# A four-layer attention and expert kernel: gather per block of 512 rows, output bias per tile, loads spread in the first attention, and a new order in the router

**Trace summary.** The page is one execution under the profiler, slowest core; times in us unless marked ns, Lnnn a source line. Parts: engine busy times, 40 slices in busy tenths (PEclk is TensorE's granted clock), DMA queues, the critical chain, the costliest instruction groups (busy, mean ns, idle before and its releaser), DMA issues. The chain is left out here.

```text
span 1416.6 us, 19028 instructions
## 1 busy us (share of the span) xinstructions
PE 1125.1 (79%) x6706; PEld 383.0 (27%) x6708; DVE 838.4 (59%) x1251; ACT 802.4 (57%) x1299; POOL 287.2 (20%) x360
## 2 busy tenths in 40 slices
PE   6675888888354633688898999999988899988887
PEld 4452121211333511222332223323221122222212
DVE  3545776763460335567778887697414566666654
ACT  3541576767010111154575675676777888887685
POOL 3100001100332140122233241253250101105100
PEclk9887899989686966587999999999998999999998
DMA  7864234421504514242432233222009909060550
GB/s 218 245 204 100 63 95 104 107 75 43 179 32 128 159 27 152 80 117 52 113 87 63 56 82 71 58 58 47 16 19 208 189 13 220 21 134 1 134 127 16
DMA packets 109271, 138.63 MB, mean 98 GB/s; under 512 B 27765, under 2 KB 91294, under 8 KB 104950
## 3 DMA queue, kind: packets, MB, share of 16 engines
q1 hardware_dynamic: 102070, 122.87, 34.4%
q0 software_dynamic: 7104, 14.53, 4.1%
HBM read 99.24 MB, written 40.51 MB: 99 GB/s over the span
## 5 line engine op out<-in xcount | busy, mean ns | idle before, releaser
L1864 ACT ACTIVATE t_prob<-t_s 128x512 f32<-128x512 f32 (+4 forms) x848 | 419.4, 564 | 209.4 <-PE t_s L1987 206.6
L1912 DVE TENSOR_REDUCE t_part_max<-t_m 128x2 f32<-128x1024 f32 (+3 forms) x448 | 440.4, 1031 | 148.4 <-PE t_m L2045 99.3
L2211 ACT ACTIVATE x_hm<-x_pu,x_b 128x1024 f32<-128x1024 f32 x256 | 271.3, 1111 | 59.7 <-PE x_pu L2264 59.7
L2005 PE MATMUL t_o<-t_prob,t_vo 128*32 128x512 f32 (+4 forms) x1696 | 216.7, 584 | 8.1 <-ACT t_prob L1864 4.2
L2264 PE MATMUL x_pu<-x_h,x_w 32*128 32x512 f32 x1024 | 150.7, 659 | 30.1 <-ACT x_hm L2211 26.6
L1987 PE MATMUL t_s<-q,k 98*128 98x512 bf16 (+8 forms) x592 | 170.6, 373 | 4.4 <-ACT t_prob L1864 4.1
L2236 DVE SCALAR_TENSOR_TENSOR x_we<-x_pe,x_b,x_wb 128x512 f32<-128x512 f32 x120 | 89.9, 749 | 114.0 <-PE x_pe L2275 113.8
L2275 PE MATMUL x_pe<-x_hm,x_w 128*32 128x512 f32 x1024 | 140.0, 619 | 6.1 <-DVE x_we L2236 4.9
L2045 PE MATMUL t_m<-k,q 48*128 48x512 bf16 (+4 forms) x640 | 111.2, 366 | 38.0 <-PEq L101 18.5
L2242 DVE TENSOR_TENSOR x_acc<-x_acc,x_we 128x512 f32<-128x512 f32 x120 | 93.7, 781 | 4.1
L1987 PE MATMUL t_s<-q,fast_k 99*128 99x512 bf16 (+3 forms) x256 | 80.9, 403 | 3.4 <-ACT t_prob L1864 3.2
(11 more groups left out here) (240 smaller groups left out, 1079.5 us busy)
## 6 DMA issues: line engine op xcount, KB each, us to landing
x_wb<-w_t SPq DMA_DIRECT2D x128, 256.0 KB, 13.0
sums<-t_osb SPq DMA_DIRECT2D x32, 256.0 KB, 2.6
q<-q_first SPq DMA_DIRECT2D x64, 96.0 KB, 2.3
q<-q_other SPq DMA_DIRECT2D x64, 96.0 KB, 2.4
k_other<-a_parts SPq DMA_DIRECT2D x12, 384.0 KB, 4.2
f_w<-in_L_ffn_W SPq DMA_DIRECT2D x16, 256.0 KB, 3.4
a_mraw<-in_mask_Bx1xSxS_bk POOLq DMA_DIRECT2D x4, 800.5 KB, 7.0
k_first<-a_parts SPq DMA_DIRECT2D x12, 256.0 KB, 3.3
```

The costliest lines, as they stand in the source:

```text
L1864: nc.scalar.activation(prob[w % path.pbufs][0:rows, h, c:], scores[r % RING][0:rows, c:], ACT.Exp, scale=DH ** -0.5).then_inc(s.ring_free, 1)
L1912: nc.vector.tensor_reduce(part_max[:, :, pair, t, part], mx[g % 2][:, :, 0:end - c], AXIS.X, ALU.max).then_inc(s.taken, 1)
L2005: last = nc.tensor.matmul(out[32 * head:32 * head + 32, c:], vo[path.turn[u] % 2][0:rows, kt, head, :], prob[w % path.pbufs][0:rows, h, c: ...
L2211: nc.scalar.activation(hm[n % HB][:], pu[n % RING][:], ACT.Gelu, bias=hw.b1[:, e:e + 1]).then_inc(active, 1)
```

**Starting point.**

| what | value |
|---|---|
| time, median of 3 runs | 1421.56 us (1419.52 to 1421.77) |
| profiled execution: its time, its span | 1418.21 us, 1416.6 us |
| busy share of the span: PE, DVE, ACT, POOL | 79%, 59%, 57%, 20% |
| 354 to 436 us (router): PE, DVE, POOL busy; granted clock | 34.75, 39.46, 31.10 us; 0.70 |
| 520 to 568 us (most of gather): PE, DVE, POOL busy; granted clock | 21.03, 24.28, 1.90 us; 0.71 |
| router: first DVE instruction, first and last scatter start | 360.94, 413.81, 433.39 us |
| gather: first and last indirect fetch start | 494.07, 514.17 us |
| gather: last DVE instruction (a split) starts, and lasts | 561.44, 1.23 us |
| gather: last store of parts issued; first load of queries issued | 566.64; 569.88 us |
| head_experts: four bias additions on GpSimd, each | 2.4 us, at 1134.0 to 1312.6 us |

**Reference program.**

```python
x = x + attention0(layernorm(x), ctx, ctx)      # 16 heads, 1601 keys
x = x + ffn0(layernorm(x))                      # 8 experts, one for each row
x = x + attention1(layernorm(x), ctx, ctx)      # causal, 16 heads
x = x + ffn1(layernorm(x))                      # 16 small experts, two for each head

def ffn0(x):                                    # N = 2048 rows, E = 8, C = N // E
    logits = x @ Wr + br
    probs = softmax(logits)
    gate, idx = max(probs), argmax(probs)
    mask = one_hot(idx, E)
    pos = cumsum(mask, axis=0) * mask           # place of the row among its expert's rows
    mask = mask * (pos < C)
    combine = gate * mask * one_hot(idx, E)[..., None] * one_hot(pos, C)
    expert_in = einsum('nd,nec->ecd', x, combine)
    h = relu(expert_in @ W1 + b1)
    eo = h @ W2 + b2
    return einsum('ecd,nec->nd', eo, combine)
```

**Modification.**

- `gather`: the program is unrolled over the four blocks, and each has its own semaphore for its four fetched tiles. The statistics, root and norm go block by block instead of by pair. GpSimd's order becomes fetch 0, fetch 1, root 0, fetch 2, root 1, fetch 3, root 2, root 3. The query loads of the second attention are issued after the stores of block 1 and no longer at the end.
- `router`: all four loads of `x` are issued ahead of the router's weights; TensorE waits for the weights only after its third projection; GpSimd adds all four biases before its first root; the choice for the first pair comes ahead of the last norm, its count ahead of the last block's transposes, and four of its small operations move to `send`.
- First attention: the closing "load" step of a block, four transfers at once, becomes four steps of one transfer each.
- `head_experts`: the output bias is added per tile of 128 rows in groups 28 to 39 and 96 to 99, each after that group's `taken`, instead of per block of four tiles.

```diff
 # first attention
-OPENING = (("fetch", 5800), ("invert", 700), ("keep", 3200), ("load", 6500))
+OPENING = (("fetch", 5800), ("invert", 700), ("keep", 3200)) + tuple((f"load{n}", 6000) for n in range(2 * DC))
...
 # router, SyncE
-            load_x(0)
-            load_x(1)
+            for i in blocks:
+                load_x(i)
             sp.dma_start(wr[:], ...
...
-            load_x(2)
             sp.wait_ge(inv_out, 16)
             load_quotient(sp, d, 2, num[2], inv[2], q_in[2])
             load_quotient(sp, d, 3, num[3], inv[3], q_in[3])
-            load_x(3)
...
 # router, GpSimd
-            bias(0)
-            bias(1)
-            scale(0)
-            bias(2)
-            scale(1)
-            bias(3)
-            scale(2)
-            scale(3)
+            for i in blocks:
+                bias(i)
+            for i in blocks:
+                scale(i)
...
 # router, VectorE
-                dve.wait_ge(l_ready, 3 + p)
+                dve.wait_ge(l_ready, 2 * p + 2)
...
             add(3)
+            choose(0)
             norm(3)
-            choose(0)
             send(0)
...
 # router, TensorE
-            pe.wait_ge(w_in, 16 * 2)
             project(0)
             project(1)
             turn(0)
             project(2)
+            pe.wait_ge(w_in, 16 * 2)
             route(0)
...
             turn_logits(2)
+            count(0)
             turn(3)
             route(3)
             turn_logits(3)
-            pe.wait_ge(added, NB)
-            count(0)
             count(1)
...
 # gather, SyncE
-            with sp.Fori(0, NB // 2) as p:
-                for b in range(2):
-                    hold(sp, split_done, p * 2 + b + 1, m.passed)
-                    store_parts(sp, d, "q", 1, parts[b], bass.ds((p * 2 + b) * TB, TB), TB, parts_out[b])
-            for b in range(2):
-                sp.wait_ge(parts_out[b], OUT * (NB // 2 + 1))
-            for u in range(2):
-                load_queries(sp, m, d, 1, causal, m.q_in[1], u)
+            for i in blocks:
+                hold(sp, split_done, i + 1, m.passed)
+                store_parts(sp, d, "q", 1, parts[i % 2], slice(i * TB, (i + 1) * TB), TB, parts_out[i % 2])
+                if i == 1:
+                    sp.wait_ge(parts_out[0], OUT)
+                    for u in range(2):
+                        load_queries(sp, m, d, 1, causal, m.q_in[1], u)
+            for b in range(2):
+                sp.wait_ge(parts_out[b], OUT * (NB // 2))
...
 # gather, GpSimd
-            for p in range(NB // 2):
-                pool.wait_ge(cleared, p + 1)
-                for j in range(p * 2 * TT, (p + 1) * 2 * TT):
+            def fetch(i):
+                pool.wait_ge(cleared, i + 1)
+                for j in range(i * TT, (i + 1) * TT):
                     nc.gpsimd.indirect_dma_start(
                         out=eo[:, j, :], ...
-                        bounds_check=T - 1, oob_is_err=False).then_inc(eo_in[p], 16)
-            for p in range(NB // 2):
-                norm.gpsimd(pool, p)
+                        bounds_check=T - 1, oob_is_err=False).then_inc(eo_in[i], 16)
...
+            fetch(0)
+            fetch(1)
+            scale(0)
+            fetch(2)
+            scale(1)
+            fetch(3)
+            scale(2)
+            scale(3)
...
 # gather, VectorE
+            def combine(i):
+                dve.wait_ge(eo_in[i], 16 * TT)
...
+            combine(0)
+            norm(0)
+            combine(1)
+            norm(1)
+            combine(2)
+            split(0)
+            norm(2)
+            combine(3)
+            split(1)
+            norm(3)
+            split(2)
+            split(3)
...
 # head_experts
-        bias_at = [i * DC * E2 + DC * E2 - 1 for i in range(NB)]
+        bias_at = {28 + n if n < NT - TT else 84 + n: (n,) for n in range(NT)}
...
-            def bias(i):
-                x = m.x[:, i * TT:(i + 1) * TT, :]
-                nc.gpsimd.tensor_tensor(x, x, hw.bo[:].unsqueeze(1).to_broadcast([P, TT, D]), ALU.add).then_inc(biased, 1)
+            def bias(g, n):
+                hold(pool, taken, g + 1, m.passed)
+                nc.gpsimd.tensor_tensor(m.x[:, n, :], m.x[:, n, :], hw.bo[:], ALU.add).then_inc(biased, 1)
```

More of the change, by code:

```diff
@@ L599, in gpsimd @@
             pool.dma_start(t.d["inverses"].rearrange("n (a c) -> n a c", a=P // H)[rows], t.sums[j][:]).then_inc(t.inv_out, 16)
-        elif name == "load":
+        elif name.startswith("load"):
             pool.wait_ge(t.inv_out, 16 * (j + 1))
-            load_quotient(pool, t.d, j, t.m.work[2 * j], t.m.work[2 * j + 1], t.x_in)
+            load_quotient(pool, t.d, j, t.m.work[2 * j], t.m.work[2 * j + 1], t.x_in, (int(name[4:]),))
     def vector(t, dve, j, name):
@@ L610, in loaded, with load_quotient @@
         pool.wait_ge(t.x_in, 16 * 2 * DC * OPENED)
-def load_quotient(eng, d, j, num, inv, sem):
+def load_quotient(eng, d, j, num, inv, sem, parts=range(2 * DC)):
     src = d["sums"].rearrange("(j h u r) c -> j u h r c", h=H, j=NB, u=2)[j, 0]
     inverses = d["inverses"].rearrange("(j h r) c -> j h r c", h=H, r=1)[j]
-    for c in range(DC):
+    for n in parts:
+        c = n // 2
         heads = slice(c * (H // DC), (c + 1) * (H // DC))
-        eng.dma_start(num[:, c, :], src[heads]).then_inc(sem, 16)
-        eng.dma_start(inv[:, c, :], inverses[heads].to_broadcast([H // DC, DH, TB])).then_inc(sem, 16)
+        if n % 2:
+            eng.dma_start(inv[:, c, :], inverses[heads].to_broadcast([H // DC, DH, TB])).then_inc(sem, 16)
+        else:
+            eng.dma_start(num[:, c, :], src[heads]).then_inc(sem, 16)
 def turn_block(nc, m, to, xn, b):
@@ L740, in _ @@
             for i in blocks:
+                if i == NB - 1:
+                    exponential(0)
                 for k in range(DC):
@@ L743, in _ @@
                     nc.scalar.copy(xT[i % 2][:, k, :], pt[k][:]).then_inc(xT_ready, 1)
-                if i == NB - 1:
-                    exponential(0)
                 act.wait_ge(logits, i + 1)
@@ L805, in choose, with send @@
                 ins.then_inc(summed, 1)
+            def send(p):
+                c = col[p]
+                ppv = pa[p][:, 0, 0:PT * E1].rearrange("p (j e) -> p j e", e=E1)
                 link(V.tensor_tensor(off_e[p][:], first_slot[:], pick[p][:], ALU.mult))
@@ L810, in choose @@
                 link(V.reciprocal(c[:, gate, :], c[:, den, :]))
-            def send(p):
-                c = col[p]
-                ppv = pa[p][:, 0, 0:PT * E1].rearrange("p (j e) -> p j e", e=E1)
                 dve.wait_ge(counted, p + 1)
@@ L880, in turn_logits @@
                 pe.wait_ge(lT_ready, i + 1)
-                if i == NB - 1:
+                if i >= 2:
                     pe.wait_ge(lowered, 1)
@@ L889, in count @@
                 to = pa[p][:, 0, 0:PT * E1]
+                pe.wait_ge(added, NB - 1 + p)
                 pe.wait_ge(picked, p + 1)
@@ L1058, in sem @@
             return m.semaphore(nc, "g_" + name)
-        norm = PairNorm(nc, ctx, m, "g_")
+        blocks = range(NB)
         eo = sb("eo", [P, NT, D])
@@ L1066, in gather @@
         bq = sb("bq", [P, DC])
+        stats = [sb(f"stats{i}", [P, TT, 6]) for i in blocks]
+        mv = [sb(f"mv{i}", [P, TT, 2]) for i in blocks]
+        ve, rstd = ([sb(f"{n}{i}", [P, TT]) for i in blocks] for n in ("ve", "rstd"))
         pa = [ctx.enter_context(nc.psum_tensor(f"g_pa{b}", [P, DC, TB], FP32)) for b in range(2)]
@@ L1069, in gather @@
         w_in, cleared, own = sem("w_in"), sem("cleared"), sem("own")
-        eo_in = [sem(f"eo_in{p}") for p in range(NB // 2)]
+        eo_in = [sem(f"eo_in{i}") for i in blocks]
+        stats_ready, ve_ready, rstd_ready, xn_ready = sem("stats"), sem("ve_ready"), sem("rstd_ready"), sem("xn_ready")
         turned, xT_ready, proj, kf_ready, split_done = (
@@ L1081, in _ @@
                 load_keys(sp, m, d, 1, causal, m.k, m.k_in[1], l)
-            for b in range(2):
-                sp.sem_inc(parts_out[b], OUT)
-            with sp.Fori(0, NB // 2) as p:
-                for b in range(2):
-                    hold(sp, split_done, p * 2 + b + 1, m.passed)
-                    store_parts(sp, d, "q", 1, parts[b], bass.ds((p * 2 + b) * TB, TB), TB, parts_out[b])
-            for b in range(2):
-                sp.wait_ge(parts_out[b], OUT * (NB // 2 + 1))
-            for u in range(2):
-                load_queries(sp, m, d, 1, causal, m.q_in[1], u)
+            for i in blocks:
[5 more added lines that the diff above has]
+                        load_queries(sp, m, d, 1, causal, m.q_in[1], u)
+            for b in range(2):
+                sp.wait_ge(parts_out[b], OUT * (NB // 2))
         @block.gpsimd
         def _(pool):
-            for p in range(NB // 2):
-                pool.wait_ge(cleared, p + 1)
-                for j in range(p * 2 * TT, (p + 1) * 2 * TT):
+            def fetch(i):
+                pool.wait_ge(cleared, i + 1)
+                for j in range(i * TT, (i + 1) * TT):
```

(103 more changed lines are left out.)

**Estimate beforehand.** The prediction saw most of the gain in gather's serial chain, where TensorE, ScalarE and VectorE take turns. Its terms gave 1421.6 - 22 (gather) - 7.5 (router) - 1 (bias) = 1391 us, range 1384 to 1400.

**Effect.** The kernel now needs 2.9% less time.

The kernel with the change takes 1379.05 us (median of 4 runs, 1375.74 to 1382.63) against 1420.54 us for the kernel before (4 runs). The ratio is 0.9708, with a 95% interval from 0.9677 to 0.9739: 41.5 us less. The forecast was 1391 us with a range from 1384 to 1400. The direction was right and the largest term nearly so; the gain was larger than the range allowed.

The account below looks back on a forecast made before the run.

Parts of the forecast that it names:

- the largest term: In gather: block-by-block work and earlier query loads start the second attention near 553, 22 us sooner.
- The gather term: In gather: VectorE starts after four tiles, blocks overlap, query loads leave the end; second attention starts 22 us sooner.
- The router term: In router: no TensorE wait for a bias column, undisturbed first norms; first scatter about 406 instead of 413.81, 7.5 us.
- the bias per tile at 1 us: In head_experts: output bias added per tile disturbs VectorE in smaller pieces, about 1 us gained.
- nothing beyond the edited places: After gather: its gain counted only up to the second attention's start, 22 us sooner; no term for unedited places.
- The spread loads: In the first attention: spreading the loads gains nothing.
- The way in which it might have ended slower: Loads of x and stores delay what they pass, bias additions hold up GpSimd's last-stage gate steps: about 1427; slower 0.02.

**Why the prediction was right in its main term and wrong in its sum.**

**The main cause.** The change made the kernel 41.5 us faster (ratio 0.9708), and most of that comes from `gather`. With the new gather alone the kernel took 1392.83 us against 1419.97, a ratio of 0.9814 or 26.4 us. Before, VectorE waited for eight fetched tiles, and then sum, norm, transposes, projection and split of a pair took turns with nothing beside them; the second pair's sum started at 535.41 though its last fetch was issued at 514.17. By block, the third block's sum starts 20.6 us after the first fetch instead of 41.3, and the second attention's first matmul 60.0 us after it instead of 81.4. Two runs took this apart: with each sum waiting for its pair's eight tiles again, 8.7 of the 21.3 us came back; with the query loads put back to the end, 3.7 us. The other 8.9 us are the remainder, which the new order of the blocks leaves as its explanation, but no run measured the overlap by itself.

**The gather term, 22 us forecast: right for the stage.** It was put together from VectorE's work by block, the wait for the first tiles, the stores' landing and the query loads. The stage itself gave 21.4 us. Two errors in it cancel in part: the last split ended 51.7 us after the first fetch (531.46 + 1.23 against 481.03), where the forecast had 49, and the way from there to the second attention's first matmul took 8.4 us, where it had 10.

**The router term, 7.5 us forecast: right in its mechanism, a little small.** TensorE no longer waited for a bias column, and the first norm took 1.38 us instead of 3.40. The stage became 8.3 us shorter up to the last scatter; with the router alone the time fell by 10.8 us (interval 7.2 to 14.3). Of the 8.4 us up to the first scatter, 4.25 were there when the third norm started, behind the two causes that the forecast names; 4.2 came behind it, where the choice and the count for the first pair were moved forward, which no run took apart. GpSimd's fixed 1.28 us per scatter did pass the whole saving on.

**A step that failed: the bias per tile at 1 us.** The forecast counted how much VectorE is slowed by additions of 2.4 us, taken one at a time. But the third and fourth ran back to back, and one VectorE sum stood 5.10 us instead of 0.69 beside them. TensorE then stood 3.01 us, and after it ran at the lower of its two clock levels: eight matmuls in 1.94 us instead of 1.06. With the bias per tile alone the kernel took 1415.51 us against 1419.97 (ratio 0.9971, interval 0.9952 to 0.9990), so the term is 4.1 us (1.4 to 6.8). In the 13 us around that place, TensorE did 88 matmuls at a granted clock of 1.00; before it did 56 at 0.74, and in five other kernels with the old bias 64 at 0.87. The row with the 5.10 us was in the trace before; a mean of 0.79 us over 105 such sums, and a start range for four additions, hid it.

**A step that failed too: nothing beyond the edited places.** The forecast let the gain of `gather` end at the second attention's first matmul. With the new gather alone the stage gave 21.3 us and the kernel 26.4. About 1 us of the difference lies ahead of the first fetch, which waits for a memset of half the size (0.91 us instead of 1.76). The rest has a place in the second attention: GpSimd waits 1.47 us instead of 2.86 to 3.16 for a store of inverses to land, and TensorE's wait for the quotient made from them and the eight matmuls behind it take 2.2 to 2.6 us in four traces with the new gather, instead of 5.0 to 7.6 in four with the old one. Why the store lands sooner is open.

**The spread loads, forecast at nothing: not settled.** Both kernels that have them show a granted clock of 0.86 instead of 0.59 to 0.77 (six kernels without) in the 12 us after TensorE waits for keys in the first attention. The router's first instruction then comes at 358.7 and 357.7 us, and at 359.9 to 362.1 in the six others. But with the loads alone the time changed by a ratio of 0.9989 (0.9970 to 1.0008). TensorE's wait ahead of that place was 4.01 us before and 3.99 us after, so a shorter wait is not the reason, and why the clock came back sooner was not shown.

**The sum.** The forecast terms make 30.5 us, 11 less than measured. By the runs of one part each, gather gave 26.4 us, the router 10.8, the bias 4.1 and the loads 1.6; the product of the ratios is 0.9700, and the whole measured 0.9708. So the missing 11 us are 3 to 4 us on each of gather, router and bias, and less on the loads. The bias's share and gather's have the places told above. The router's excess over its 8 us in the stage lies inside its interval and was not located.

**The way in which it might have ended slower** did not come: the inverses were issued at 362.07, 4.4 us after the router's start (3.9 before), and one quotient load made VectorE wait 0.36 us. The paced bias additions did not hold up GpSimd's gate steps: they started at 1108.5 to 1137.6 and from 1289.6, and the last block's gate steps lay between, with starts from 1242.8 to 1269.3.

**What to carry to other kernels.**

Where engines take turns on a pair of blocks, work out each engine's own time for one block and lay the blocks over each other; that sum was right here to 1 us, with errors of 2.7 and 1.6 us that cancel in part. Look for the single longest instruction of each kind, not only the mean: one VectorE sum of 5.10 us among 105 was worth 4 us of the kernel, because TensorE's wait was followed by a stretch at the lower clock. When a helper engine's work is paced by the main one's progress, it can start just after the main engine has what it needs; here it was then the helper that waited. And compare more than two traces before a difference between stages is read: a stretch with the same instructions took 492.3 to 499.6 us here, while a gain that no edit aimed at stood out in four traces against four.

**What the runs showed of the hardware that was not expected.**

A VectorE operation with two SBUF inputs did not get in between two GpSimd additions that ran back to back: it lasted 5.09 to 5.10 us in all six traces that have the pair, and ended 0.56 us after the second in the kernel before. In the other order the GpSimd addition is the longer one: 1.14 us instead of 0.72, while the VectorE sum kept its 0.69 us.

The profiled execution of the kernel before also had the lower clock over its last two projections (eight matmuls in 3.78 and 3.75 us), where the kernel with the bias per tile alone and all five others with one part of the change had 1.99 and 1.96 to 1.97, and the kernel with the whole change 3.64 and 1.97. So 2 us of the 40.0 between the two spans lie in the last 13 us, where no instruction was changed.
